# A graph convolution and a transformer block: the products of x with the GNN's weights, inside the adjacency's loop

### What does this kernel compute?

```python
# x: (1250, 512) f32; src, dst: 41250 edges, sorted by dst; edge_attr_3: (41250, 3)
def gnn(x, src, dst, edge_attr, lin_w, lin_b, conf_w, conf_b):
    w    = sigmoid(edge_attr @ conf_w.T + conf_b)[:, 0]
    deg  = zeros(1250).at[src].add(1.0)
    dis  = where(deg > 0, rsqrt(deg), 0.0)
    norm = dis[src] * dis[dst] * w
    out  = zeros_like(x).at[dst].add(x[src] * norm[:, None])
    return out @ lin_w.T + lin_b

x = x + gnn(layernorm(x), src, dst, edge_attr_3, lin_w, lin_b, conf_w, conf_b)
x = x + block(layernorm(x))     # router, two attentions, cross attention, MLP
```

### What does the change do?

The 120 matmuls of `y_product` leave the preamble. TensorE runs two of them in each group of the loop, behind the group's second and fourth chunk, from group 1 to group 60. The preamble keeps the degrees and the turns of x; the turned halves of all ten tiles now stay in SBUF until the loop has used them, in ten places of their own (four of them in the weights' staging area, so they are written after the weights are split), and the turns go through four PSUM banks instead of two. ScalarE reads each product out of PSUM inside the loop, scaled by dis as it does so, in groups 8, 14, ... 62, and rounds it; in those groups it makes no key, and VectorE makes all five. In return ScalarE's keys begin with group 5 instead of 12. GpSimd's ten subtractions are spread over the loop with the tiles. The weights are loaded after the small inputs, and the preamble's order on each engine is changed.

```diff
-ACT_FROM = 12
+ACT_FROM = 5
+XT_BANKS = [2048, 2560, 3072, 3584]
+Y_STEP = EC // NT
+Y_EVERY = 6
+Y_READ = 8
...
-        x_turned = [[view(OREG + 2048 * b + 1024 * i, F16, KD, TP) for i in range(2)] for b in range(2)]
+        places = [OREG, OREG + 2048, WSL + UNIT + ROW, WSL + UNIT + ROW + 2048, R1 + 51200, R1 + 56576] + [WST + 2048 * i for i in range(4)]
+        x_turned = [[view(at + 1024 * i, F16, KD, TP) for i in range(2)] for at in places]
...
+        def y_read_in(g):
+
+            t, r = divmod(g - Y_READ, Y_EVERY)
+            return t if r == 0 and 0 <= t < NT else None
+
         def by_act(c):
-            return c % GC == ACT_AT and c >= GC * ACT_FROM
+            return c % GC == ACT_AT and c >= GC * ACT_FROM and y_read_in(c // GC) is None
+
+        def y_matmul(c):
+
+            g, r = divmod(c, GC)
+            q = 2 * (g - 1) + (r == 3)
+            return (q // 12, q % 12 // 3, q % 3) if r in (1, 3) and g >= 1 and q < 12 * NT else None
...
-            load(LIN, A["lin_w"])
             sp.dma_start(attr, A["attr_t"]).then_inc(attr_in, 16)
             sp.dma_start(confw[:, :], A["conf"].broadcast_to([TP, 4])).then_inc(conf_in, 16)
             sp.dma_start(dst_i, A["dst_t"]).then_inc(dst_in, 16)
+            load(LIN, A["lin_w"])
...
-            for t in range(NT):
-                pool.wait_ge(y_high, t + 1)
-                g.tensor_tensor(y_halves[:, t, 1, :], y_scaled[t % 2], y_halves[:, t, 0, :], ALU.subtract).then_inc(y_low, 1)
+            pool.sem_inc(y_low, 2 * Y_STEP)
+            pool.wait_ge(table_ready, 1)
+            edges = pool.value_load(passes[0:1, 0:1], min_val=EC, max_val=EC * ((N - 1) // WIN + 1))
+            with pool.Fori(0, edges, EC) as e0:
+                for t in range(NT):
+                    pool.wait_ge(y_high, e0 + Y_STEP * (t + 1))
+                    g.tensor_tensor(y_halves[:, t, 1, :], y_scaled[t % 2], y_halves[:, t, 0, :], ALU.subtract).then_inc(y_low, Y_STEP)
+                pool.wait_ge(y_low, e0 + (EC + 2 * Y_STEP))
+            pool.sem_inc(y_all, 1)
...
             def x_turn(t):
                 pe.wait_ge(x_normal, t + 1)
-                if t >= 2:
-                    pe.wait_ge(xT_low, t - 1)
+                if t >= 4:
+                    pe.wait_ge(xT_low, t - 3)
                 for k in range(KD):
-                    last = nc.tensor.transpose(PS[:, 2048 + 512 * (t % 2) + TP * k:2048 + 512 * (t % 2) + TP * (k + 1)],
+                    last = nc.tensor.transpose(PS[:, XT_BANKS[t % 4] + TP * k:XT_BANKS[t % 4] + TP * (k + 1)],
                                                xs[:, t, 128 * k:128 * (k + 1)], ident[0:TP, 0:TP])
                 last.then_inc(x_transposed, 1)
 
-            def y_product(t):
-                pe.wait_ge(xT_low, t + 1)
-                if t >= 2:
-                    pe.wait_ge(y_copied, t - 1)
-                hi, lo = x_turned[t % 2]
-                for k in range(KD):
-                    for j, (x_, w_) in enumerate(((hi, WH[0]), (hi, WL[0]), (lo, WH[0]))):
-                        last = mm_(PS[0:TP, O_BANK - 512 + 512 * (t % 2):O_BANK - 512 + 512 * (t % 2) + D], x_[:, k, :], w_[:, k, :],
-                                   start=(k == 0 and j == 0), stop=(k == KD - 1 and j == 2))
-                last.then_inc(y_done, 1)
+            def y_product(e0, t, k, j):
+                if (k, j) == (0, 0):
+                    pe.wait_ge(y_copied, e0 + Y_STEP * (t + 1))
+                x_, w_ = ((0, WH[0]), (0, WL[0]), (1, WH[0]))[j]
+                last = mm_(PS[0:TP, XT_BANKS[2 + t % 2]:XT_BANKS[2 + t % 2] + D], x_turned[t][x_][:, k, :], w_[:, k, :],
+                           start=(k == 0 and j == 0), stop=(k == KD - 1 and j == 2))
+                if (k, j) == (KD - 1, 2):
+                    last.then_inc(y_done, Y_STEP)
 
             mm_(DEG, zeros[:, :], iota[:, 0:NT], start=True, stop=False)
-            x_turn(0)
-            x_turn(1)
             pe.wait_ge(hi_ready, 1)
-            degrees(0)
-            degrees(1)
+            for part in range(3):
+                degrees(part)
+            for t in range(3):
+                x_turn(t)
+            degrees(3)
+            x_turn(3)
+            x_turn(4)
+            for part in range(4, 8):
+                degrees(part)
+                x_turn(part + 1)
+            degrees(8)
+            x_turn(9)
+            degrees(9)
+            mm_(DEG, zeros[:, :], iota[:, 0:NT], start=False, stop=True).then_inc(deg_done, 1)
+
+            pe.sem_inc(hot_free, RING)
+            pe.wait_ge(xT_low, NT)
             pe.wait_ge(w_split, 1)
-            for t in range(NT):
-                y_product(t)
-                if t + 2 < NT:
-                    x_turn(t + 2)
-                if t + 2 < HOT_PARTS and t < 3:
-                    degrees(t + 2)
-                if 4 <= t < HOT_PARTS - 1:
-                    degrees(t + 1)
-            mm_(DEG, zeros[:, :], iota[:, 0:NT], start=False, stop=True).then_inc(deg_done, 1)
-
-            pe.sem_inc(hot_free, RING)
             pe.wait_ge(table_ready, 1)
             edges = pe.value_load(passes[0:1, 0:1], min_val=EC, max_val=EC * ((N - 1) // WIN + 1))
             with pe.Fori(0, edges, EC) as e0:
...
                         last = mm_(window_acc(c // GC), lo_hot[:, c, 0:TP], key_halves[:, c % RING, :, half],
                                    start=(c % GC == 0 and half == 1), stop=(c % GC == GC - 1 and half == 0))
                     last.then_inc(hot_free, 1)
+                    if y_matmul(c) is not None:
+                        y_product(e0, *y_matmul(c))
...
-            pe.wait_ge(y_low, NT)
+            pe.wait_ge(y_all, 1)
...
-            act.wait_ge(w_loaded, 16)
-            a_(WH[0], w_in, ACT.Copy, scale=WS).then_inc(lin_high, 1)
-
             def normalise(t):
                 a_(xs[:, t, :], xs[:, t, :], ACT.Identity, scale=rstd[:, t:t + 1], bias=nmr[:, t:t + 1]).then_inc(x_normal, 1)
 
-            def y_out(t):
-                act.wait_ge(y_done, t + 1)
-                a_(xs[:, t, :], PS[0:TP, O_BANK - 512 + 512 * (t % 2):O_BANK - 512 + 512 * (t % 2) + D], ACT.Copy).then_inc(y_copied, 1)
+            def y_out(e0, t):
+                act.wait_ge(y_done, e0 + Y_STEP * (t + 1))
+                act.wait_ge(y_low, e0 + Y_STEP * (t + 1))
+                a_(y_scaled[t % 2], PS[0:TP, XT_BANKS[2 + t % 2]:XT_BANKS[2 + t % 2] + D], ACT.Identity,
+                   scale=dis[:, t:t + 1]).then_inc(y_copied, Y_STEP)
+                act.wait_ge(y_copied, e0 + Y_STEP * (t + 3))
+                a_(y_halves[:, t, 0, :], y_scaled[t % 2], ACT.Copy).then_inc(y_high, Y_STEP)
 
             def half_root(i):
                 s, e = HALVES[i]
...
 
             half_root(0)
             act.wait_ge(x_scale, 1)
-            normalise(0)
-            normalise(1)
+            x_after = {4: (bounds_ready, 1), 5: (logit_ready, 1), 6: (w_split, 1)}
+            for t in range(3):
+                normalise(t)
             for t in range(NT):
                 act.wait_ge(x_transposed, t + 1)
-                if t >= 2:
-                    act.wait_ge(y_done, t - 1)
-                a_(x_turned[t % 2][0], PS[:, 2048 + 512 * (t % 2):2048 + 512 * (t % 2) + KD * TP].rearrange("p (k n) -> p k n", n=TP),
+                if t in x_after:
+                    act.wait_ge(*x_after[t])
+                a_(x_turned[t][0], PS[:, XT_BANKS[t % 4]:XT_BANKS[t % 4] + KD * TP].rearrange("p (k n) -> p k n", n=TP),
                    ACT.Copy).then_inc(xT_high, 1)
-                if t == 0:
+                if t == 1:
                     half_root(1)
-                if t + 2 == HALVES[1][0]:
+                if t + 3 == HALVES[1][0]:
                     act.wait_ge(x_scale, 2)
-                if t + 2 < NT:
-                    normalise(t + 2)
-                if t >= 1:
-                    y_out(t - 1)
+                if t + 3 < NT:
+                    normalise(t + 3)
+                if t == 4:
+                    act.wait_ge(w_loaded, 16)
+                    a_(WH[0], w_in, ACT.Copy, scale=WS).then_inc(lin_high, 1)
                 if t == 5:
                     act.wait_ge(logit_ready, 1)
                     a_(ew, ew, ACT.Sigmoid, bias=confw[:, 3:4]).then_inc(ew_ready, 1)
-            y_out(NT - 1)
+            act.sem_inc(y_copied, 2 * Y_STEP)
             act.wait_ge(deg_done, 1)
             a_(deg[:, :], DEG, ACT.Copy).then_inc(deg_read, 1)
             act.wait_ge(deg_safe, 1)
...
             act.wait_ge(deg_log, 1)
             a_(dis[:, :], dis[:, :], ACT.Exp, scale=-0.5).then_inc(deg_root, 1)
             act.wait_ge(dis_ready, 1)
-            for t in range(NT):
-                if t >= 2:
-                    act.wait_ge(y_low, t - 1)
-                a_(y_scaled[t % 2], xs[:, t, :], ACT.Identity, scale=dis[:, t:t + 1]).then_inc(y_tmp, 1)
-                act.wait_ge(y_tmp, t + 1)
-                a_(y_halves[:, t, 0, :], y_scaled[t % 2], ACT.Copy).then_inc(y_high, 1)
-
```

(56 more changed lines are left out.)

### What does the profiler show before the change?

The page is one execution under the profiler, slowest core; times in us unless marked ns, Lnnn a source line. Parts: engine busy times, 40 slices in busy tenths (PEclk is TensorE's granted clock), DMA queues, the critical chain, the costliest instruction groups (busy, mean ns, idle before and its releaser), DMA issues.

```text
span 1603.5 us, 37689 instructions
## 1 busy us (share of the span) xinstructions
PE 1458.6 (91%) x15322; PEld 889.3 (55%) x15322; DVE 1082.0 (67%) x1606; ACT 800.7 (50%) x1099; POOL 398.4 (25%) x233
## 2 busy tenths in 40 slices
PE   4978799499999999899999989999999997799898
PEld 3756567254556565554455655446565564455565
DVE  6699966365888887463788749569889865565200
ACT  4369833221877878412467651237878781222000
POOL 2030032250122112540011134411211226584000
PEclk9989999699999999999999999999999999799999
DMA  4000041220000000020000000310000002401000
GB/s 123 1 1 2 9 113 53 79 79 1 2 2 2 2 2 2 28 86 1 2 2 2 2 28 27 90 34 2 2 2 2 2 2 68 101 27 53 13 26 26
DMA packets 12237, 44.20 MB, mean 28 GB/s; under 512 B 3693, under 2 KB 3943, under 8 KB 8646
## 3 DMA queue, kind: packets, MB, share of 16 engines
q1 hardware_dynamic: 10775, 39.47, 8.3%
q10 hardware_dynamic: 1308, 2.56, 0.7%
HBM read 34.35 MB, written 7.68 MB: 26 GB/s over the span
## 4 chain that ended last, share of the span: by engine, by line
PE 66%; DVE 16%; issue 9%; ACT 5%; PEld 1%; DMA 1%; POOL 1%; DVEq 0%; ACTq 0%; SPq 0%; POOLq 0%
PE PS L726 18%; PE PS L759 8%; PE PS L851 7%; PE PS L868 7%; PE PS L741 5%; DVE arena L1431 4%; PE PS L927 4%; PE PS L771 4%; DVE arena L1573 3%; PE PS L931 3%; PE PS L929 3%; ACT arena L1180 2%; PE PS L853 2%; DVE arena L1563 1%; POOL arena L571 1%
## 5 line engine op out<-in xcount | busy, mean ns | idle before, releaser
L726 PE MATMUL PS<-arena 128*128 128x512 f16 (+1 forms) x1728 | 316.7, 346 | 30.6 <-DVEq L1542 16.6
L1573 DVE TENSOR_REDUCE arena<-PS 128x2 f32<-128x1024 f32 (+7 forms) x316 | 313.0, 997 | 32.6 <-PE PS L868 25.2
L1171 ACT ACTIVATE arena<-PS 128x1024 f32<-128x1024 f32 (+4 forms) x324 | 266.4, 822 | 113.0 <-PE PS L853 82.4
L571 POOL TENSOR_TENSOR arena<-arena 128x708 f16<-128x708 f32 (+9 forms) x81 | 136.3, 1683 | 687.6 <-ACT arena L1180 687.6
L1563 DVE TENSOR_TENSOR arena<-arena 128x708 f16<-128x708 f32 (+7 forms) x243 | 239.5, 986 | 61.7 <-ACT arena L1180 59.0
L1180 ACT ACTIVATE arena<-arena 128x1024 f16<-128x1024 f32 (+4 forms) x324 | 275.4, 851 | 0.0
L726 PEld LDWEIGHTS PS<-arena 128*128 x1728 | 170.6, 99 | 176.2 <-issue 42.1
L927 PEld LDWEIGHTS PS<-arena 128*128 128x128 f16 (+1 forms) x2040 | 183.1, 97 | 122.0 <-issue 90.5
L927 PE MATMUL PS<-arena 128*128 128x65 f16 (+1 forms) x2040 | 220.2, 195 | 24.9 <-DVE arena L1608 13.8
L851 PE MATMUL PS<-arena 64*128 64x354 f16 (+8 forms) x1944 | 218.3, 330 | 2.3 <-ACT arena L1188 2.1
L929 PE MATMUL PS<-arena 128*128 128x64 f16 (+1 forms) x2040 | 217.8, 192 | 0.0
(11 more groups left out here) (216 smaller groups left out, 1639.5 us busy)
## 6 DMA issues: line engine op xcount, KB each, us to landing
arena<-x_spill SPq DMA_DIRECT2D x2, 2240.0 KB
arena<-in_tm_w SPq DMA_DIRECT2D x4, 1024.0 KB, 4.8
arena<-in_up_w SPq DMA_DIRECT2D x4, 1024.0 KB, 4.9
arena<-in_dn_w SPq DMA_DIRECT2D x4, 1024.0 KB, 4.9
x_spill<-arena SPq DMA_DIRECT2D x4, 896.0 KB
arena<-in_sp_w SPq DMA_DIRECT2D x3, 1024.0 KB, 5.0
arena<-in_cr_w SPq DMA_DIRECT2D x3, 1024.0 KB, 4.9
out<-arena SPq DMA_DIRECT2D x10, 250.0 KB
```

The source lines that it names most:

```text
L726: last = mm_(PS[:, b * ACC + s:b * ACC + e], w[:, k, ds(m * 128, 128)], v[:, k, s:e], start=(k == 0 and i == 0), stop=(k == KD - 1 and i = ...
L1171: a_(e32[u % 3][0:rows_, :, 0:e - s], PS[0:rows_, at:at + 1024].rearrange("p (h c) -> p h c", h=2)[:, :, 0:e - s], ACT.Exp).then_inc(S["ex ...
L1573: v.tensor_reduce(part_max[g % 2][0:rows_, :, t - CHUNKS[c][0], r], PS[0:rows_, at0:at0 + 1024].rearrange("p (h c) -> p h c", h=2)[:, :, 0 ...
```

### What were the times without the change?

| what | before |
|---|---|
| time, median of 3 runs | 1605.08 us (1600.97 to 1605.18) |
| the profiled execution: its own time, its span | 1605.26 us, 1603.5 us |
| TensorE (PE), busy over the span | 1458.6 us (91%) |
| VectorE (DVE) | 1082.0 us (67%) |
| ScalarE (ACT) | 800.7 us (50%) |
| GpSimd (POOL) | 398.4 us (25%) |
| VectorE's first key of the adjacency's loop starts at | 82.46 us, after 6.06 us idle |
| TensorE's last degree matmul of the preamble starts at | 83.88 us |
| VectorE's last work of the loop ends, ScalarE's first copy of the adjacency starts | about 197.6 us, 197.76 us |
| granted clock, share of full speed, 60 to 90, 90 to 120, 120 to 150 us | 1.00, 0.77, 1.00 |

### What was predicted before the run?

TensorE bounds the kernel up to 82 us; without the products VectorE bounds the preamble, as it does the loop. Preamble -17, keys +1, late TensorE groups +2 sum to -14 us: 1591 us, range 1583 to 1602.

### Did it help?

Run time went up by 1.1%.

The changed kernel takes 1621.10 us (median of 4 runs, 1620.26 to 1622.91) against 1604.24 us before in the same measurement: a ratio of 1.0108, 95% interval 1.0096 to 1.0120. It is slower by 17 us. It had been forecast 14 us faster.

A forecast was written before the change was run, and what follows sets the result against it.

The forecast's parts named there:

- the preamble is then bound by VectorE: Preamble: without the products, VectorE's 53.4 us of work is the limit; loop starts at about 65 us, a gain of 17.
- 11 us added for all waits: Preamble: estimated allowance for the start, waits on turned tiles, GpSimd's split of the weights and the last degrees.
- two matmuls with the weights fit beside the ten matmuls of a group: Loop: TensorE needs 1.49 us a group with two products, just under the group's 1.55 us.
- the loop would lose 2 to 3 us: Loop: +1 us for VectorE's keys, and 1 to 2 us for groups in which TensorE is late.
- The path to a slower kernel that had been named: Loop: matmuls, key wait and products add up to 2.01 us a group; 60 groups lose 28 us; slower: chance 0.08.
- GpSimd's subtractions: Loop: all ten remain, so their cost is left as it is; a group of five keys took 4.84 instead of 1.66 us.

### Why was the prediction wrong?

The kernel was forecast to go from 1605 to 1591 us and went to 1621.1 us; a slower kernel had been given a chance of 0.08.

- **The main cause: the preamble turned into a chain of hand-overs.** The adjacency's loop starts at 97.77 us instead of 82.46: 15.3 of the 16.4 us between the two profiled executions. From the fifth of the ten parts on, TensorE was given the part's degree matmuls ahead of the turn of the next tile of x, and VectorE the low half of that tile ahead of its next one-hot. So a part went one-hot (VectorE, 2.31 us), degrees (TensorE, 3.68), turn (1.07), copy (ScalarE, 0.59), low half (VectorE, 0.68), and only then the next one-hot: 8.23 us a part. At the start of the preamble the first low half waited 10.1 us behind three parts of degrees. In all VectorE waited 36.7 us for turned tiles, against 12.9 us before the change. Putting the turns ahead of the degrees, with nothing else changed, started the loop at 71.08 us and took 1596.59 us, 24.5 us less than the change and 0.44% less than the kernel before the change (ratio 0.9956, 0.9939 to 0.9973). With the turns moved only in the last five parts it took 1605.53 us.

- **The step that failed: "the preamble is then bound by VectorE", with 11 us added for all waits.** The forecast took VectorE's 53.4 us of work as the limit once the products were gone, added 11 us and had the loop start at 65 us. The amount of work was right: VectorE was busy 53.1 us ahead of the loop. The waits were 97.77 - 53.1 = 44.7 us. The sum treated VectorE's queue as one that can run ahead of the others. The diff showed that it can't: each low half depends on a turn that stands, in TensorE's queue, behind degrees which depend on VectorE's one-hot just before. Before the change the tiles were turned two ahead, and TensorE's ten products were work to do in the meantime. Reading the queues of two engines side by side, as pairs of "who waits for whom", would have given it, at 6 to 8 us a part, from durations that the trace of before already had.

- **The second miss, in the same step: TensorE's pace.** The degrees of a part take 2.04 us in the middle of the preamble before the change, and 3.68 us after it; the turns 0.59 and 1.07. Before, the first 66 degree matmuls also took 7.15 us, about half that pace, and the pace rose about the end of the first product: it took 5.36 us from 33.65 us on, the degrees behind it 2.04 and the next product 2.78. After, the products are gone from there, and the pace rose only in the loop, at about 103.5 us. The granted-clock column reads 1.00 for these slow stretches in both kernels; where extra matmuls were added at the start it reads 0.50 from 24 to 46 us, for the same 3.62 us a part, so the pace of the changed preamble is that of the lower level, 1.2 GHz. The Trainium skill, page "TensorE: Matmul & The Clock Gate", section "Wait — 56ns, not 53.3ns?", has 426.7 ns from start to start for 512 columns at 1.2 GHz and 215.7 at 2.4. The trace of before agrees, with weight loads 0.43 us apart in the first product, and in a later one 69.48 - 66.86 = 2.62 us from its first matmul to the turn behind its twelve, 0.218 us each. The pace makes each turn of the chain longer but does not make the chain: with TensorE brought to full pace in some parts, a part with the old order still took 6.14 us, twice VectorE's 2.99 us of work in it, and the kernel 1618.79 us. Its share of the loss is an estimate: five such parts at 8.23 - 6.14 = 2.1 us, and the first three parts of degrees at 10.70 - 3 * 2.04 = 4.6 us, make about 15 us. So the old order at full pace might have started the loop about where it started before the change; no run had the whole preamble at full pace. With the turns first in the whole preamble and the pace unchanged, TensorE and not VectorE is its limit: it is busy 29.41 of 30.00 us from 30 us on, and the loop starts at 71.08 us instead of the 65 forecast.

- **The loop came out as forecast.** It was said that two matmuls with the weights fit beside the ten matmuls of a group, and that the loop would lose 2 to 3 us. A group still takes 1.54 us, and the loop 116.84 us instead of 115.30, +1.5. VectorE is busy 115.61 us of it, and is still the limit.

- **The path to a slower kernel that had been named was another one.** It put a group of the loop at 2.01 us, with TensorE as its limit, and the time at 1616 us. The time came out near it, but a plain group stayed at 1.54 us, and only one group at the loop's start and the loop's last addition waited for TensorE, 0.59 and 0.40 us: a right-looking number for a cause that the trace rules out.

- **GpSimd's subtractions cost what they cost before.** Bunched at the start of the loop, the ten ran while three groups of five keys took 4.84, 5.08 and 3.42 us instead of 1.62 (the forecast had 1.66), 8.5 us more in all; spread out, each goes with one group of five that takes 2.48 instead of 1.63 us, 0.85 us each and 8.5 us for ten. Their cost had been left in the sum as it was, and rightly. The Trainium skill, page "SBUF — State Buffer", section "SBUF: two separate sides", says that VectorE and GpSimd share a port pair, and that where VectorE's operation needs it, the one that starts first holds it for its whole instruction while the other blocks. The trace of the change agrees as far as 0.85 us of VectorE's time go with each 1.23-us subtraction. That the keys need this pair is not shown, and no run here took the subtractions away.

### What carries over to other kernels?

When work leaves a queue, ask what else it did there: it kept engines apart, or gave one of them something to do while another caught up. The new bound is not the busiest engine's sum of work until its waits are followed through the other queues; write out one period as a chain, engine by engine, and compare it with that engine's own work. Here the same work in another order on one engine, with what the next stage needs put first, was worth 24.5 us, more than the 17 us that the change lost.

### What was not expected of the hardware?

TensorE kept half its pace through the whole changed preamble, also from 24.85 to 42.5 us, where degrees and turns follow each other without a gap. So it did with the turns first in the whole preamble, where it was busy 29.41 of 30.00 us: 3.63 us a part up to the loop, at 71 us. In the changed kernel the granted-clock column reads 1.00 there, and 0.50 at the same pace in the kernel with extra matmuls; so ahead of the first step in that column the time of equal instructions is the better witness, 3.68 against 2.04 us for 33 degree matmuls. The kernel with extra matmuls and the better order had two times, about 1600 and 1611 us, with no change in its program; why is open.
